# Up products of the expert blocks as three float32r products of split parts, gate values kept in PSUM

**Trace summary.** How to read it: one execution, slowest core, us unless ns; L and a number is a source line. 1 busy time by engine, 2 the same in 40 slices (tenths; PEclk the granted TensorE clock), 3 DMA queues, 4 the chain that set the end, 5 groups by cost and what they waited for, 6 DMA issues and landing times.

```text
span 2500.2 us, 37244 instructions
## 1 busy us (share of the span) xinstructions
PE 2379.8 (95%) x13046; PEld 1362.0 (54%) x13046; DVE 1968.0 (79%) x3834; ACT 1230.6 (49%) x1507; POOL 297.9 (12%) x338
## 2 busy tenths in 40 slices
PE   5788999999999999999999999999999999999999
PEld 5547888888887777833333333333333333333335
DVE  6786765555557667499999999999999999999974
ACT  3631111111111111166777777777777777777773
POOL 1276740000000000000000000000000430440000
PEclk9898999999999999999999999999999999999999
DMA  7038895544554444201101101101230440441002
GB/s 268 30 133 313 306 252 176 172 171 169 174 175 141 172 149 149 81 6 26 21 7 26 26 2 26 26 10 17 34 86 1 61 51 10 60 60 22 6 2 68
DMA packets 136553, 230.49 MB, mean 92 GB/s; under 512 B 22464, under 2 KB 105312, under 8 KB 133216
## 3 DMA queue, kind: packets, MB, share of 16 engines
q1 hardware_dynamic: 115856, 190.52, 26.2%
q0 software_dynamic: 18176, 36.75, 6.2%
q10 hardware_dynamic: 2384, 1.40, 0.2%
HBM read 178.22 MB, written 49.88 MB: 91 GB/s over the span
## 4 chain that ended last, share of the span: by engine, by line
PE 77%; DVE 16%; issue 3%; POOL 2%; DMA 1%; ACT 0%; DVEq 0%; ACTq 0%; SPq 0%; POOLq 0%
PE bank L919 19%; PE bank L1033 19%; PE sc L955 16%; DVE r L1359 14%; PE bank L968 11%; PE bank L955 5%; PE sc L1018 2%; PE sc L833 1%; POOL slot_rows L529 1%; POOL slot_rows L535 1%; PE sc L913 1%; PE bank L1007 1%; PE sc L1086 1%; DMA r<-in_L_attn_x_dram 1%; PE bank L828 0%
## 5 line engine op out<-in xcount | busy, mean ns | idle before, releaser
L1359 DVE TENSOR_REDUCE r<-bank 128x1 f32<-128x512 f32 x2006 | 1252.0, 682 | 94.4 <-PE bank L919 90.9
L764 ACT ACTIVATE r<-sc 128x1024 f32<-128x1024 f32 x1024 | 992.3, 1021 | 405.7 <-PE sc L1018 403.9
L919 PE MATMUL bank<-turned 48*128 48x512 f32 x2006 | 714.0, 472 | 47.1 <-DVE r L1359 14.7
L919 PEld LDWEIGHTS bank<-turned 48*128 48x128 f32 x2006 | 284.2, 183 | 729.5 <-DVE r L1359 636.9
L1033 PE MATMUL bank<-r 128*17 128x512 f32 x4096 | 539.1, 598 | 0.1
L1018 PE MATMUL sc<-turned 50*128 50x512 f32 x2048 | 460.7, 403 | 2.2 <-ACT r L764 0.9
L741 ACT ACTIVATE r<-r 128x512 f32<-128x512 f32 x156 | 98.3, 630 | 697.7 <-DVE r L1320 697.7
L955 PE MATMUL sc<-r 128*128 128x256 f32 x1872 | 434.1, 383 | 2.9 <-ACT r L730 1.5
L955 PEld LDWEIGHTS sc<-r 128*128 128x128 f32 x1872 | 353.2, 191 | 61.7 <-issue 11.9
L1018 PEld LDWEIGHTS sc<-turned 50*128 50x128 f32 x2048 | 275.3, 185 | 22.5 <-ACT r L764 10.1
L968 PE MATMUL bank<-r 128*128 128x256 f32 x1248 | 277.4, 381 | 0.0
(11 more groups left out here) (165 smaller groups left out, 1167.9 us busy)
## 6 DMA issues: line engine op xcount, KB each, us to landing
r<-in_L_ffn_W_dram SPq DMA_DIRECT2D x78, 1024.0 KB, 6.8
r<-in_L_ffn_Wo_dram SPq DMA_DIRECT2D x39, 1024.0 KB, 5.4
turned<-qk_parts SPq DMA_DIRECT2D x168, 128.0 KB
slot_rows<-qk SPq DMA_DIRECT2D x13, 771.0 KB, 16.7
r<-slot_rows SPq DMA_DIRECT2D x39, 256.0 KB, 5.5
slot_out<-r SPq DMA_DIRECT2D x39, 256.0 KB, 2.2
qk_parts<-r POOLq DMA_DIRECT2D x32, 256.0 KB, 5.5
qk_parts<-qk POOLq DMA_DIRECT2D x32, 256.0 KB, 5.5
```

The costliest lines, as they stand in the source:

```text
L764: nc.scalar.activation(pexp[kt % 2][s], sc[s], ACT.Exp).then_inc(s_exp, 1)
L919: mm(dst, qT[p][r * HR:r * HR + SROWS, q0:q0 + P], kT[p][r * HR:r * HR + SROWS, k * 512:(k + 1) * 512], start=True, stop=True).then_inc(s_ ...
L1359: V.tensor_reduce(mx[:, r, t, k:k + 1], bank[held], AX_X, ALU.max).then_inc(s_mr, 1)
```

**Starting point.**

| what | value |
|---|---|
| time, median of 3 | 2500.36 us (2500.16 to 2502.27) |
| the profiled execution's own time | 2502.14 us |
| its span in the profile | 2500.2 us |
| TensorE (PE) busy | 2379.8 us, 95% |
| VectorE (DVE) busy | 1968.0 us, 79% |
| ScalarE (ACT) busy | 1230.6 us, 49% |
| GpSimd (POOL) busy | 297.9 us, 12% |
| VectorE busy from 500 to 600 us | 56.71 of 100 us |
| TensorE busy from 500 to 600 us | 100.00 of 100 us |
| granted TensorE clock from 500 to 600 us | 1.00 |

**Computes.**

```python
def _expert(x, g, b, W1, b1, W2, b2, Wo, bo):
    x = _layernorm(x, g, b)
    x1 = x @ W1 + b1                                     # 256 -> 1024
    x2 = jnp.clip(x @ W2 + b2, -20.0, 20.0)              # 256 -> 1024, the gate
    hidden = jnp.clip(x1 * (x2 * jax.nn.sigmoid(x2)), -10000.0, 10000.0)
    return jnp.clip(hidden @ Wo + bo, -10000.0, 10000.0) # 1024 -> 256
```

**Modification.** From block 11 on, ScalarE rounds the up weights (each unit's columns) and the block's turned rows to float32r (the high parts). GpSimd subtracts to get the low parts of the weights, VectorE those of the rows. TensorE then adds up three float32r products (high x high, high x low of the rows, low of the weights x high) in place of each float32 product. From block 10 on VectorE writes the biased gate and the gated product back to PSUM, and reads them there for the last clip, so that an up bank is free only after that clip. The max products beside the blocks start at block 14 with one use in two units in place of block 26 with one use in every unit. GpSimd loads the second pair of heads later, between its splits. Layout of the new tiles and semaphore names are left out of the diff.

```diff
--- before.py
+++ after.py
@@ -91,7 +91,8 @@
     return token_chunk(k // 4) // P + k % 4
 
 
-EARLY, EARLY_STEP = 26, 1
+SPLIT_FROM = 11
+EARLY, EARLY_STEP = 14, 2
 EARLY_ROW = MAXMM // 2 + 4
 
 
...
@@ -566,10 +578,27 @@
         for i in range(2):
             pool.wait_ge(s_his[i], 16 * 2 * NC)
         pool.wait_ge(s_los, 16 * 4 * NC)
-        for p in range(2):
-            ones_rows(p, 2 * p)
-            load_pair(pool, p, p, s_kq0)
-            pool.wait_ge(s_kq0, 16 * LOADS * (p + 1))
+        ones_rows(0, 0)
+        load_pair(pool, 0, 0, s_kq0)
+
+        def low_part(t, p, u):
+
+
+            pool.wait_ge(s_uh, UNITS * (t - SPLIT_FROM) + u + 1)
+            cols = slice(2 * u * P, 2 * (u + 1) * P)
+            nc.gpsimd.tensor_tensor(up_low[p][:, :, cols], w_up[p][:, :, cols], up_high[:, p, :, cols].bitcast(F32),
+                                    ALU.subtract).then_inc(s_ul, 1)
+
+        for t in range(SPLIT_FROM, NBLK):
+            if t == SPLIT_FROM + 4:
+                pool.wait_ge(s_ul, UNITS * (t - SPLIT_FROM))
+                ones_rows(1, 2)
+            if t == SPLIT_FROM + 7:
+                pool.wait_ge(s_kq0, 16 * LOADS)
+                load_pair(pool, 1, 1, s_kq0)
+            for u in range(UNITS):
+                low_part(t, t % 2, u)
+        pool.wait_ge(s_ul, UNITS * (NBLK - SPLIT_FROM))
         pool.wait_ge(s_up, UNITS * (NBLK - 1))
         for i in range(2):
             for r in range(B):
@@ -731,23 +760,40 @@
                                            scale=eprm[p][:, 2 * HC + c:2 * HC + c + 1],
                                            bias=eprm[p][:, 2 * HC + DC + c:2 * HC + DC + c + 1])
             ins.then_inc(s_hT, 1)
+            if isinstance(t, int) and t >= SPLIT_FROM:
+                act.wait_ge(s_hT, t + 1)
+                nc.scalar.copy(h_parts[:, p, 0], hT[p]).then_inc(s_hh, 1)
+
+        def high_part(t, p, u):
+
+
+            act.wait_ge(s_wu[p], 32 * (t // 2 + 1))
+            cols = slice(2 * u * P, 2 * (u + 1) * P)
+            nc.scalar.copy(up_high[:, p, :, cols], w_up[p][:, :, cols]).then_inc(s_uh, 1)
 
         def expert_block(t, p, ahead=True):
+            if isinstance(t, int) and t == SPLIT_FROM - 1:
+                for i in range(2):
+                    act.wait_ge(s_his[i], 16 * 2 * NC)
+                act.wait_ge(s_los, 16 * 4 * NC)
             for u in range(UNITS):
                 k = UNITS * t + u
                 act.wait_ge(s_x2, k + 1)
                 if later(k):
                     act.wait_ge(s_hc, k - 1)
                 nc.scalar.activation(sil[u % 2], x2c[u % 2], ACT.Silu).then_inc(s_sl, 1)
+                if isinstance(t, int) and ahead and t + 1 >= SPLIT_FROM:
+                    high_part(t + 1, 1 - p, u)
             if ahead:
                 affine(t + 1, 1 - p)
 
         affine(0, 0)
         expert_block(0, 0)
-        with act.Fori(0, (NBLK - 3) // 2) as i:
+        with act.Fori(0, SPLIT_FROM // 2 - 1) as i:
             for p in range(2):
                 expert_block(2 * i + 1 + p, 1 - p)
-        expert_block(NBLK - 2, 1)
+        for t in range(SPLIT_FROM - 2, NBLK - 1):
+            expert_block(t, t % 2)
         expert_block(NBLK - 1, 0, ahead=False)
 
 
@@ -941,17 +987,28 @@
                 turn_rows(0, bank[7])
 
         def up(t, p):
-            pe.wait_ge(s_hT, t + 1)
-            pe.wait_ge(s_wu[p], 32 * (half(t, p) + 1))
+            split = isinstance(t, int) and t >= SPLIT_FROM
+            if split:
+                pe.wait_ge(s_hl, t - SPLIT_FROM + 1)
+            else:
+                pe.wait_ge(s_hT, t + 1)
+                pe.wait_ge(s_wu[p], 32 * (half(t, p) + 1))
             for u in range(UNITS):
                 k = UNITS * t + u
-                for j, done, read in ((1, s_gp, s_x2), (0, s_up, s_hc)):
+                for j, done, read in ((1, s_gp, s_x2), (0, s_up, s_hid)):
                     bk = bank[(3 if j else 1) + u % 2]
                     if later(k):
                         pe.wait_ge(read, k - 1)
+                    if split and j:
+                        pe.wait_ge(s_ul, UNITS * (t - SPLIT_FROM) + u + 1)
                     for i in range(2):
                         h0 = (2 * u + i) * P
-                        for c in range(DC):
+                        for m in range(3 * DC if split else 0):
+                            c = m // 3
+                            w = (up_high[:, p], up_high[:, p], up_low[p])[m % 3]
+                            ins = mm(bk[:, i * BLK:(i + 1) * BLK], w[:, j * DC + c, h0:h0 + P],
+                                     h_parts[:, p, int(m % 3 == 1), c, :], start=(m == 0), stop=(m == 3 * DC - 1))
+                        for c in range(0 if split else DC):
                             ins = mm(bk[:, i * BLK:(i + 1) * BLK], w_up[p][:, j * DC + c, h0:h0 + P], hT[p][:, c, :],
                                      start=(c == 0), stop=(c == DC - 1))
                     ins.then_inc(done, 1)
@@ -980,11 +1037,12 @@
         pe.wait_ge(s_qkr, 2 * NC)
         for t in range(3):
             expert_block(t, t % 2)
-        with pe.Fori(1, EARLY // 2 - 1) as i:
+        with pe.Fori(1, SPLIT_FROM // 2) as i:
             for p in range(2):
                 expert_block(2 * i + 1 + p, 1 - p)
-        pe.wait_ge(s_kq0, 16 * LOADS)
-        for t in range(EARLY - 1, NBLK - 1):
+        for t in range(SPLIT_FROM, NBLK - 1):
+            if t == EARLY:
+                pe.wait_ge(s_kq0, 16 * LOADS)
             expert_block(t, t % 2)
         down(NBLK - 2, 1)
         up(NBLK - 1, 0)
@@ -1103,7 +1161,7 @@
 
         pe.wait_ge(s_hT, NBLK)
         for s in range(2):
-            pe.wait_ge(s_hc, UNITS * NBLK - 1 + s)
+            pe.wait_ge(s_hid, UNITS * NBLK - 1 + s)
             scores(0, 0, 0, 0, s)
         down(NBLK - 1, 0)
         pe.wait_ge(s_x2, UNITS * NBLK)
@@ -1312,12 +1370,14 @@
                 dve.wait_ge(s_ep, t + 1)
             if later(k):
                 dve.wait_ge(s_sl, k - 1)
+            stays = isinstance(t, int) and t >= SPLIT_FROM - 1
             for i in range(2):
-                ins = V.tensor_scalar(x2c[u % 2][:, i, :], bank[3 + u % 2][:, i * BLK:(i + 1) * BLK],
+                src = bank[3 + u % 2][:, i * BLK:(i + 1) * BLK]
+                ins = V.tensor_scalar(src if stays else x2c[u % 2][:, i, :], src,
                                       eprm[p][:, HC + 2 * u + i:HC + 2 * u + i + 1], CLIP_GATE, ALU.add, ALU.min)
             ins.then_inc(s_xa, 1)
             dve.wait_ge(s_xa, k + 1)
-            V.tensor_scalar(x2c[u % 2], x2c[u % 2], -CLIP_GATE, None, ALU.max).then_inc(s_x2, 1)
+            V.tensor_scalar(x2c[u % 2], two(bank[3 + u % 2]) if stays else x2c[u % 2], -CLIP_GATE, None, ALU.max).then_inc(s_x2, 1)
 
         def hidden(t, p, u):
 
@@ -1326,12 +1386,15 @@
             dve.wait_ge(s_up, k + 1)
             if u == 0 and later(t):
                 dve.wait_ge(s_dn, t - 1)
+            stays = isinstance(t, int) and t >= SPLIT_FROM - 1
             for i in range(2):
-                ins = V.scalar_tensor_tensor(hid[p][:, 2 * u + i, :], bank[1 + u % 2][:, i * BLK:(i + 1) * BLK],
+                src = bank[1 + u % 2][:, i * BLK:(i + 1) * BLK]
+                ins = V.scalar_tensor_tensor(src if stays else hid[p][:, 2 * u + i, :], src,
                                              eprm[p][:, 2 * u + i:2 * u + i + 1], sil[u % 2][:, i, :], ALU.add, ALU.mult)
             ins.then_inc(s_hc, 1)
             dve.wait_ge(s_hc, k + 1)
-            V.tensor_scalar(hid[p][:, 2 * u:2 * u + 2, :], hid[p][:, 2 * u:2 * u + 2, :], CLIP, -CLIP,
+            V.tensor_scalar(hid[p][:, 2 * u:2 * u + 2, :],
+                            two(bank[1 + u % 2]) if stays else hid[p][:, 2 * u:2 * u + 2, :], CLIP, -CLIP,
                             ALU.min, ALU.max).then_inc(s_hid, 1)
 
         def block_out(t, p):
...
@@ -1401,16 +1464,20 @@
                     beside(t, u)
                 hidden(t, p, u - 1)
             hidden(t, p, UNITS - 1)
+            if isinstance(t, int) and ahead and t + 1 >= SPLIT_FROM:
+                dve.wait_ge(s_hh, t + 2 - SPLIT_FROM)
+                V.tensor_tensor(h_parts[:, 1 - p, 1], hT[1 - p], h_parts[:, 1 - p, 0].bitcast(F32),
+                                ALU.subtract).then_inc(s_hl, 1)
             if ahead and (not isinstance(t, int) or t >= 1):
                 block_out(t - 1, 1 - p)
 
         dve.wait_ge(s_wcp, 5)
         params(0, 0)
         expert_block(0, 0)
-        with dve.Fori(0, EARLY // 2 - 1) as i:
+        with dve.Fori(0, SPLIT_FROM // 2 - 1) as i:
             for p in range(2):
                 expert_block(2 * i + 1 + p, 1 - p)
-        for t in range(EARLY - 1, NBLK - 1):
+        for t in range(SPLIT_FROM - 2, NBLK - 1):
             expert_block(t, t % 2)
         expert_block(NBLK - 1, 0, ahead=False)
         block_out(NBLK - 1, 0)
```

(21 more changed lines are left out.)

**Estimate beforehand.** TensorE was taken to bound the expert blocks, with VectorE becoming the second limit. 28 blocks at 2.25 us gave 63 us, less 10 us for max products: 2500 - 53 = 2447 us, 8 times in 10 between 2415 and 2487 us.

**After the run.** The kernel now needs 1.4% less time.

| | before | after |
|---|---|---|
| median of 4 | 2501.32 us (2500.16 to 2505.0) | 2465.24 us (2462.47 to 2473.6) |
| span of the profiled execution | 2500.2 us | 2463.7 us |
| ratio | 1 | 0.9859, 95% interval 0.9833 to 0.9885 |

The account below looks back on a forecast made before the run.

Parts of the forecast that it names:

- Main cause: Expert blocks: 96 float32r products replace 32 float32 up products; TensorE's block 2.7 us shorter, 2.25 us gained after VectorE's loss.
- float32r product: Up products on TensorE: 0.112 us per 256 columns, half of 0.225 us for 512, if weight loads stay hidden; 10.8 us.
- TensorE's block: Expert block on TensorE: from 21.16 us to 18.4 us, before VectorE's loss.
- The rival: Up products: weight loads show, 0.153 us a product, 1.2 us more a block, 2534 us; slower given 0.10.
- VectorE's loss: Expert blocks: VectorE, 3.0 us a unit against TensorE's 2.7, lags after the earlier block's output; TensorE loses about 0.5 us a block.
- The max products: Beside every second unit: two reductions of 0.68 us fall on a VectorE with little room; 10 us taken off the gain.
- PSUM operands: VectorE's clips: two a unit read PSUM, estimated at 0.6 us instead of 0.43 us; up bank held until the last clip.
- a 28th block: Expert blocks: the gain of 2.25 us a block was counted times 28 blocks, 63 us.

**Why the prediction was nearly right, and where it was wrong.**

The forecast was 2447 us, between 2415 and 2487 us; measured were 2465 us.

**Main cause.** TensorE's up products got shorter: three float32r products of 256 columns take 0.357 us, where one float32 product took 0.43 us, and a block without max products went from 21.16 to 19.57 us. With the split alone taken back the kernel took 2516 us, and the same 27 blocks 43.7 us more. This step held in direction, its size was too large: of the 53 us forecast 36 us came.

**The float32r product was mis-sized.** It was taken as half a product of 512 columns, 0.112 us; it takes 0.119 us. TensorE's block, forecast at 18.4 us, takes 18.73 us; that is the plain block of a kernel with the clips in SBUF and GpSimd's subtractions left out, where TensorE never waits. That the two lie so close is in part luck, as two errors worked against each other. In the changed kernel's timeline the down products and the turning of rows take 466.70 - 459.97 = 6.73 us and 479.55 - 479.12 = 0.43 us by distances between starts, 0.5 us less than the 7.07 and 0.6 us of the forecast, which took the whole length of a merged row of the timeline, the modelled end of its last product included. That leaves 18.73 - 6.73 - 0.43 = 11.57 us for the 96 products, 0.8 us more than the 10.8 us forecast. The rival, a weight load that shows and 0.153 us a product, did not come true: the pace is close to that of the columns.

**VectorE's loss was mis-sized.** It was forecast as the second limit that takes back 0.5 us a block. It is the second limit, and it takes 19.57 - 18.73 = 0.84 us of a block, most of it one stop before a bank that is not clipped yet, and the start after it. The clip out of PSUM takes 0.69 us, not 0.6 us, but the next instruction starts after 0.61 us; so the unit comes to 0.91 + 0.61 + 0.91 + 0.61 = 3.04 us by distances between starts, as forecast. The reason given, that VectorE lags after the output of the earlier block, does not hold for the block without max products: VectorE had caught up and waited 0.49 us for a gate bank (beside max products it has no such wait), and TensorE stopped because its own unit, 2.86 us, is shorter than the 3.12 us that VectorE needs from a gate bank to the last clip. With a third of the up products left out, 3.8 us of TensorE's work a block, the kernel gained only 7 us, and by estimate at most 11.5 us more went to a lower clock after longer waits: of these 27 x 3.8 = 103 us little is to be had from TensorE alone. Together the two terms, 18.73 instead of 18.4 us and 0.84 instead of 0.5 us, are 27 x (0.33 + 0.34) = 18 us.

**The max products** were taken at 10 us lost. In the 27 blocks it was 38.5 - 32.1 = 6.4 us, by what the blocks took above 27 plain ones after and before. That the spread helps once TensorE waits for VectorE was not forecast: with the max products started at block 26 again, one use in every unit, the 27 blocks took 7.4 us more.

**A missed step: what PSUM was for.** The forecast counted the PSUM operands as a cost alone. They are the condition of the gain. With the clips back in SBUF the kernel took 2532 us, 67 us more than with them in PSUM and more than before the change: clips took 1.31 us on average, and one that began beside GpSimd's subtraction of 2.38 us ended 0.28 us after it. With GpSimd's subtractions left out as well they took 0.43 us, and the kernel 2433 us. The trace of the kernel before could have told it, in a part where GpSimd makes parts for attention:

```profile
217.27 1.28 POOL L552 TENSOR_TENSOR qk<-qk,r 128x512 fp32r<-128x512 f32 x1
217.85 1.00 DVE L1320 TENSOR_SCALAR r<-r 128x512 f32<-128x512 f32 x1
```

This clip, too, ended just after GpSimd's subtraction, by 0.30 us, and took 1.00 us; from 500 us on, with GpSimd idle, the clips took 0.43 us. The Trainium skill states in "SBUF — State Buffer", section "SBUF: two separate sides", that VectorE and GpSimd share a port pair as an exclusive lock, which VectorE needs for operations in a mode that uses two ports or, against a GpSimd operation that reads SBUF, with two SBUF inputs; whichever starts first holds it for its whole instruction, and the other blocks. The traces agree for VectorE as the one that blocks: clips of 2.3 us beside GpSimd, 0.43 us without. By the Trainium skill, "VectorE: DVE Perf Modes", section "Why PSUM operands drop a tier", the faster float32 mode needs both SBUF read ports, and any PSUM operand keeps a float32 operation at the plain speed; here that price is 0.69 instead of 0.43 us. What it buys shows in the changed kernel, where 137 clips out of PSUM from 460 to 960 us began while GpSimd subtracted, and each took 0.69 us, as here:

```profile
461.40 2.36 POOL L589 TENSOR_TENSOR up_low<-r,up_high 128x1024 fp32r<-128x1024 f32 x1 [0.92 <-ACT up_high L772]
462.07 0.69 DVE L1396 TENSOR_SCALAR r<-sc 128x512 f32<-128x512 f32 x1
```

Sum over the 27 blocks: 27 x (21.16 - 19.57) = 42.9 us gained, 6.4 us lost to the max products, 36.5 us left; the profiled span fell by the same 36.5 us. Against the 53 us forecast: 18 us less by the two mis-sized terms, 2.25 us less because a 28th block was counted that lies outside the stretch, where nothing was gained, and 3.6 us more by the max products.

**What to carry to other kernels.**

When work is given to GpSimd, price it on VectorE first: here a subtraction that GpSimd had ample time for would have made the kernel slower than before, had VectorE's clips stayed in SBUF, and a slower operand in PSUM was the cheaper way. The trace before can show such a hold-up where the two engines already meet. When the first engine is made faster, work out the cycle of the engine that frees its banks; here VectorE took back 0.84 us of the 2.43 us a block that TensorE had gained, and 3.8 us a block less on TensorE was then worth 7 us in the whole kernel. Small work beside an engine that TensorE waits for was better spread thin here, by 7.4 us.

**What the hardware showed unexpectedly.**

A wait that looks short can cost the clock of TensorE afterwards. In the kernel with the clips in SBUF most blocks with max products take about 23.05 or 24.55 us. In one of the longer ones TensorE waited 2.43 us and resumed at 678.97 us; its windows there (busy us of PE, PEld, DVE, ACT, POOL, then the granted clock):

```profile
676.00:678.00 2.00, 0.53 (x5) 0.32 (x3) 2.00 (x3) 1.04 (x2) 0.65 (x1) 1.00 0.00 0
678.00:679.00 1.00, 0.04 (x1) 0.04 (x1) 0.97 (x4) 0.53 (x1) 0.40 (x1) 0.94 0.00 0
679.00:680.00 1.00, 1.00 (x5) 1.00 (x6) 1.00 (x1) 0.00 (x0) 1.00 (x1) 0.50 0.00 0
...
682.00:683.00 1.00, 1.00 (x7) 0.95 (x6) 0.97 (x4) 0.47 (x1) 0.00 (x0) 0.85 0.00 0
```

The granted clock is 0.50 from 679 to 682 us, the lower level (1.2 GHz of 2.4), and back at 1.00 from 683 us; products start 0.213 us apart there (679.77, 680.41 us: three in 0.64 us), not 0.119 us. In the block before it TensorE waited 2.44 us, to 655.90 us, and the clock stayed at 1.00, so the wait alone doesn't decide it. Of the 21 blocks that took over 23 us, 12 had a mean granted clock of 0.92 to 0.94 and took 24.4 to 24.6 us; the nine at 1.00 took 23.0 to 23.8 us. At 1.5 us each, some 18 of the 67 us that this kernel took more than the changed one were, by estimate, the clock. In the changed kernel, with waits of at most 1.1 us, the granted clock was 1.00 in each 100 us from 200 to 1000 us.

VectorE's subtraction for the low part of the rows takes 1.38 us in the changed kernel, where GpSimd subtracts beside it, and 0.69 us in the kernel without GpSimd's subtractions. It may be the same hold-up, though it ends 0.55 us after GpSimd's subtraction (464.31 against 463.76 us) and not 0.28 us; it ends 2.4 us before the up products that need it start (466.70 us), so it costs TensorE nothing.
